# Another common order of steps for five engines, with GpSimd's weight splits and additions moved

### What does this kernel compute?

```python
emb = layernorm(x) + ctx
q, k, v = emb @ wq + bq, emb @ wk + bk, emb @ wv + bv
ek, ew = exp(k - max_k), exp(w - max_w)            # w: pos_bias inside a band of 32
y = sigmoid(q) * (ew @ (ek * v)) / (ew @ ek)
a = layernorm(y @ wo + bo + emb) * gamma + beta
x = x + tanh(g_xattn) * (layernorm(relu(a @ w1 + b1) @ w2 + b2 + a) * gamma + beta)
xf = layernorm(x)
topk_scores, topk_idx = top_k(xf @ gate_w.T, 2)    # 8 experts
total_probs = sum(one_hot(topk_idx) * softmax(topk_scores))
h1, h2 = split(xf @ w12[e].T)                      # for every expert e
x = x + tanh(g_ffn) * sum_e total_probs[e] * (silu(h1) * h2) @ w3[e].T
```

### Which lines change?

Only the numbers of the places change; every engine does the same instructions in another order. GpSimd now comes to low part 0 and to three of the four additions of beta ahead of "z1 stats" 0, to low parts 1 to 5 between "z1 stats" 1 and 2, and to low parts 6 and 7 between gathers 5 and 6. The lines that bear on the order around these:

```diff
-    "x stats": (0, 1, 9, 14),
+    "x stats": (0, 1, 9, 21),
-    "keys and values": (7, 8, 19, 20),
-    "query": (12, 13, 40, 42),
-    "key maximum": (21, 22, 28, 29),
-    "ekv": (24, 27, 30, 31),
-    "x + beta": (26, 44, 45, 50),
-    "aft": (36, 43, 64, 68),
-    "y": (41, 52, 79, 81),
+    "keys and values": (5, 6, 29, 31),
+    "emb": (7, 8, 23, 32),
+    "key maximum": (11, 15, 40, 41),
+    "query": (13, 18, 48, 49),
+    "aft": (19, 36, 63, 64),
+    "ekv": (20, 26, 45, 46),
+    "x + beta": (33, 35, 42, 66),
+    "y": (37, 47, 60, 68),
...
-    "z1 stats": (62, 63, 84, 86),
-    "n1": (66, 69, 85, 88),
+    "z1 stats": (53, 56, 84, 86),
+    "n1": (57, 58, 85, 87),
...
-    "scores": (124, 138),
-    "top 2": (128, 139),
-    "route": (130, 160),
+    "scores": (127, 138),
+    "top 2": (130, 136),
+    "route": (132, 181),
...
-WEIGHTS_AT = {"band": 4, "exp": 10, "ew": 11, "gate low": 34, "order": 67, "rank": 144, "inverse": 152, "owners": 167}
+WEIGHTS_AT = {"band": 4, "exp": 10, "ew": 12, "gate low": 52, "order": 59, "rank": 143, "inverse": 151, "owners": 166}
-HI_AT = [23, 35, 38, 39, 53, 57, 58, 59]
-LO_AT = [32, 37, 46, 47, 48, 77, 78, 82]
-IN_AT = [112, 120, 126, 127, 142, 143, 147, 148, 155, 156, 166, 247, 255, 257, 276, 277]
+HI_AT = [22, 24, 34, 38, 39, 50, 70, 71]
+LO_AT = [30, 62, 75, 78, 79, 82, 228, 229]
+IN_AT = [114, 115, 116, 131, 141, 148, 150, 156, 157, 161, 163, 249, 250, 259, 260, 267]
-GATHER_AT = [133, 149, 151, 153, 198, 199, 202, 205, 206, 220, 221, 229, 250, 251, 258]
-CHUNK_AT = [165, 170, 175, 186, 197, 207, 222, 227]
-BLOCK_IN_AT = [172, 173, 179, 181, 183, 189, 194, 200, 208, 212, 217, 224, 228, 232, 236]
+GATHER_AT = [123, 128, 134, 145, 146, 173, 234, 236, 243, 245, 261, 262, 263, 268, 269]
+CHUNK_AT = [165, 168, 174, 184, 194, 208, 216, 225]
+BLOCK_IN_AT = [169, 170, 177, 180, 187, 191, 196, 201, 204, 210, 213, 218, 223, 227, 233]
```

More of the change, by code:

```diff
@@ L66 @@
 STEP_AT = {
-    "x stats": (0, 1, 9, 14),
-    "emb transposed": (2, 3, 16, 18),
-    "emb": (5, 6, 15, 17),
-    "keys and values": (7, 8, 19, 20),
-    "query": (12, 13, 40, 42),
-    "key maximum": (21, 22, 28, 29),
-    "ekv": (24, 27, 30, 31),
-    "ek and ekv transposed": (25, 33, 54, 55),
-    "x + beta": (26, 44, 45, 50),
-    "aft": (36, 43, 64, 68),
-    "y": (41, 52, 79, 81),
-    "emb + bo": (49, 51, 60, 61),
-    "attention": (56, 65, 80, 87),
-    "z1 stats": (62, 63, 84, 86),
-    "n1": (66, 69, 85, 88),
@@ L82 @@
[L82 to L92, removed]
-    "scores": (124, 138),
-    "top 2": (128, 139),
-    "route": (130, 160),
-    "probs transposed": (137,),
-}
@@ L99 @@
-WEIGHTS_AT = {"band": 4, "exp": 10, "ew": 11, "gate low": 34, "order": 67, "rank": 144, "inverse": 152, "owners": 167}
-HI_AT = [23, 35, 38, 39, 53, 57, 58, 59]
-LO_AT = [32, 37, 46, 47, 48, 77, 78, 82]
-IN_AT = [112, 120, 126, 127, 142, 143, 147, 148, 155, 156, 166, 247, 255, 257, 276, 277]
-HID_AT = [119, 122, 132, 135, 140, 141, 145, 154, 159, 164, 168, 252, 254, 256, 273, 274]
-OUT_AT = [131, 136, 146, 150, 161, 162, 163, 246, 249, 253, 259, 260, 266, 267, 280, 281]
-SUM_AT = [157, 158, 169, 248, 262, 263, 272, 283]
@@ L107 @@
-GATHER_AT = [133, 149, 151, 153, 198, 199, 202, 205, 206, 220, 221, 229, 250, 251, 258]
-CHUNK_AT = [165, 170, 175, 186, 197, 207, 222, 227]
-BLOCK_IN_AT = [172, 173, 179, 181, 183, 189, 194, 200, 208, 212, 217, 224, 228, 232, 236]
-BLOCK_HID_AT = [171, 174, 178, 184, 185, 192, 193, 201, 210, 215, 216, 223, 233, 237, 238]
-BLOCK_T_AT = [176, 182, 187, 190, 196, 203, 209, 213, 218, 225, 230, 234, 239, 241, 243]
-BLOCK_OUT_AT = [180, 188, 191, 195, 204, 211, 214, 219, 226, 231, 235, 240, 242, 244, 245]
@@ L113 @@
-Y_GATHER_AT = [261, 264, 265, 268, 269, 270, 279, 282]
-ROWS_AT = [271, 278]
+    "x stats": (0, 1, 9, 21),
+    "emb transposed": (2, 3, 27, 28),
+    "keys and values": (5, 6, 29, 31),
+    "emb": (7, 8, 23, 32),
+    "key maximum": (11, 15, 40, 41),
+    "query": (13, 18, 48, 49),
+    "ek and ekv transposed": (14, 25, 54, 55),
+    "emb + bo": (16, 17, 43, 44),
+    "aft": (19, 36, 63, 64),
+    "ekv": (20, 26, 45, 46),
+    "x + beta": (33, 35, 42, 66),
+    "y": (37, 47, 60, 68),
+    "attention": (51, 61, 76, 80),
@@ new lines @@
+    "z1 stats": (53, 56, 84, 86),
+    "n1": (57, 58, 85, 87),
+    "a": (65, 67, 88, 96),
+    "a + b2": (69, 81, 92, 105),
+    "feed forward 0": (72, 74, 97, 98),
+    "feed forward 1": (73, 77, 100, 101),
+    "feed forward 2": (83, 93, 102, 112),
+    "z2 stats": (89, 91, 106, 118),
+    "z2 times gamma": (90, 95, 107, 121),
+    "x1": (94, 99, 117, 122),
+    "xf": (103, 104, 120, 129),
+    "xf low": (108, 109, 113, 264),
+    "xf transposed": (110, 111, 126, 133),
+    "scores": (127, 138),
@@ new lines @@
+    "top 2": (130, 136),
+    "route": (132, 181),
+    "probs transposed": (139,),
+}
+WEIGHTS_AT = {"band": 4, "exp": 10, "ew": 12, "gate low": 52, "order": 59, "rank": 143, "inverse": 151, "owners": 166}
+HI_AT = [22, 24, 34, 38, 39, 50, 70, 71]
+LO_AT = [30, 62, 75, 78, 79, 82, 228, 229]
+IN_AT = [114, 115, 116, 131, 141, 148, 150, 156, 157, 161, 163, 249, 250, 259, 260, 267]
+HID_AT = [119, 124, 125, 135, 140, 144, 152, 154, 158, 159, 167, 242, 252, 253, 254, 275]
+OUT_AT = [137, 142, 147, 149, 160, 162, 164, 244, 251, 255, 256, 257, 265, 266, 277, 283]
@@ new lines @@
+SUM_AT = [153, 155, 175, 246, 247, 248, 272, 281]
+GATHER_AT = [123, 128, 134, 145, 146, 173, 234, 236, 243, 245, 261, 262, 263, 268, 269]
+CHUNK_AT = [165, 168, 174, 184, 194, 208, 216, 225]
+BLOCK_IN_AT = [169, 170, 177, 180, 187, 191, 196, 201, 204, 210, 213, 218, 223, 227, 233]
+BLOCK_HID_AT = [171, 172, 182, 183, 188, 192, 197, 200, 205, 209, 214, 219, 222, 230, 235]
+BLOCK_T_AT = [176, 178, 186, 190, 193, 198, 203, 206, 211, 215, 220, 224, 232, 237, 239]
+BLOCK_OUT_AT = [179, 185, 189, 195, 199, 202, 207, 212, 217, 221, 226, 231, 238, 240, 241]
@@ L115 @@
+Y_GATHER_AT = [270, 271, 273, 274, 278, 279, 280, 282]
+ROWS_AT = [258, 276]
 HID_SLOTS = 4
```

### What did one profiled run look like?

One profiled execution on the slowest core, in us unless ns is written; L12 is line 12 of the kernel. 1 busy time (PEld: TensorE's weight loads), 2 busy tenths in 40 slices (PEclk: granted clock), 3 DMA queues, 4 the chain that ended last, 5 costly groups with the idle time before them and its releaser, 6 DMA issues.

```text
span 120.5 us, 2049 instructions
## 1 busy us (share of the span) xinstructions
PE 108.8 (90%) x588; PEld 85.5 (71%) x588; DVE 83.3 (69%) x285; ACT 61.9 (51%) x154; POOL 49.1 (41%) x64
## 2 busy tenths in 40 slices
PE   5689799996999999999999998699999987999960
PEld 5577578983999779886768554478888865574640
DVE  0879899988966856997889986833435220629982
ACT  0254769949955689437241125347768662130400
POOL 1449145999424422420000077677710000377600
PEclk9999999999999999999999999999999999999997
DMA  3899992000000000002029812113894111012114
GB/s 102 241 292 288 377 421 120 5 0 3 0 0 0 0 5 0 0 0 90 0 71 308 317 33 68 44 59 77 85 60 95 44 45 50 22 48 61 44 24 174
DMA packets 8075, 11.06 MB, mean 92 GB/s; under 512 B 1416, under 2 KB 5512, under 8 KB 8064
## 3 DMA queue, kind: packets, MB, share of 16 engines
q1 hardware_dynamic: 6464, 8.87, 21.7%
q0 software_dynamic: 736, 1.51, 8.2%
q10 hardware_dynamic: 864, 0.56, 1.7%
HBM read 9.14 MB, written 1.79 MB: 91 GB/s over the span
## 4 chain that ended last, share of the span: by engine, by line
issue 29%; PE 28%; POOL 18%; DMA 11%; DVE 6%; SPq 3%; ACT 2%; POOLq 1%
POOL hr L433 9%; PE bank L1062 6%; PE bank L1076 6%; DMA ex<-experts_in 6%; POOL ex_lo L418 4%; POOL yg L440 3%; DMA cx<-ctx_in 3%; PE bank L987 3%; PE bank L989 3%; PE bank L988 3%; DMA yg<-y_dram,pos_id 2%; POOL x L425 2%; PE bank L1074 2%; PE bank L1226 1%; ACT n L833 1%
## 5 line engine op out<-in xcount | busy, mean ns | idle before, releaser
L433 POOL DMA_INDIRECT hr<-xf_dram,row_id x15 | 14.5, 964 | 19.6 <-DVE row_id L683 15.4
L925 ACT ACTIVATE hid<-bank 128x512 f32<-128x512 f32 (+1 forms) x17 | 9.6, 571 | 19.8 <-PE bank L989 13.6
L412 POOL TENSOR_TENSOR rstd<-ve,mhalf 128x2 f32<-128x2 f32 x16 | 11.0, 693 | 18.7 <-DVE ve L502 18.4
L1226 PE MATMUL bank<-hid,ex 128*128 128x512 f32 (+1 forms) x36 | 15.4, 549 | 0.3 <-DVE hid L724 0.3
L440 POOL DMA_INDIRECT yg<-y_dram,pos_id x8 | 7.6, 950 | 18.4 <-DMA y_dram<-ys 16.3
L724 DVE TENSOR_TENSOR hid<-hid,bank 128x512 f32<-128x512 f32 (+1 forms) x17 | 10.9, 652 | 5.5 <-PE bank L989 3.7
L987 PE MATMUL bank<-xfT_hi,ex_hi 128*128 128x512 f32 x32 | 14.4, 451 | 0.0
L706 DVE TENSOR_TENSOR bhid<-bhid,bank 128x256 f32<-128x256 f32 x15 | 6.3, 421 | 9.3 <-ACT bhid L904 9.1
L989 PE MATMUL bank<-xfT_hi,ex_lo 128*128 128x512 f32 x32 | 12.6, 393 | 0.0
L988 PE MATMUL bank<-xfT_lo,ex_hi 128*128 128x512 f32 x32 | 12.5, 391 | 0.0
L418 POOL TENSOR_TENSOR ex_lo<-ex,ex_hi 128x512 fp32r<-128x512 f32 x8 | 10.0, 1270 | 5.6 <-ACT ex_hi L822 5.6
(11 more groups left out here) (146 smaller groups left out, 247.8 us busy)
## 6 DMA issues: line engine op xcount, KB each, us to landing
ex<-experts_in SPq DMA_DIRECT2D x4, 768.0 KB, 9.2
pall<-p_dram SPq DMA_DIRECT2D x8, 256.0 KB, 4.8
x<-x_in SPq DMA_DIRECT2D x4, 128.0 KB, 3.0
cx<-ctx_in SPq DMA_DIRECT2D x4, 128.0 KB, 3.6
w<-w_in SPq DMA_DIRECT2D x2, 256.0 KB, 4.2
y_dram<-kv SPq DMA_DIRECT2D x8, 64.0 KB, 2.4
y_dram<-ys SPq DMA_DIRECT2D x7, 64.0 KB, 1.5
wa<-wa_in SPq DMA_DIRECT2D x1, 256.0 KB, 3.7
```

The source lines that it names most:

```text
L412: pool.tensor_tensor(rstd[:, norm, tok(b)], ve[:, norm, tok(b)], mhalf[:, :], ALU.pow).then_inc(rstd_done[norm], 1)
L433: pool.indirect_dma_start(gathered(j), None, xf_dram[:, :], bass.IndirectOffsetOnAxis(row_id[:, j:j + 1], 0)).then_inc(ld_chunk[j // CHUNK ...
L1226: mm = pe.matmul(y_bank(v, i)[:, tokens], ex[:, v, cut], hid[:, u % HID_SLOTS, tokens], start=(c == 0), stop=(c == ECH - 1))
```

### How long did it take before?

| | us |
|---|---|
| median of three runs | 122.42 |
| lowest, highest | 122.26, 123.65 |
| the profiled execution's own time | 122.23 |
| its span in the profile | 120.5 |

### What did the forecast say?

VectorE bounds work ahead of the ranking until about 28 us, TensorE afterwards; routed blocks then wait for GpSimd's row gathers. Sum: 122.4 - 2.0 + 3.5 - 1.7 = 122.2 us; predicted 122.0 us, range 119.4 to 124.6.

### What happened to the run time?

The edit cost 0.89% of the run time.

| | before | changed |
|---|---|---|
| median, us (22 runs each) | 122.25 | 123.37 |
| ratio to before, 95% interval | | 1.0089 (1.0074 to 1.0104) |
| the profiled execution's own time, us | 122.23 | 123.10 |
| its span, us | 120.5 | 121.4 |
| mean granted TensorE clock in it | 0.993 | 0.986 |

What follows compares the result with a forecast made beforehand.

Steps and rivals of the forecast that it cites:

- The front: Work ahead of the row gathers: first normalisation about 1 us earlier, rank 1 us earlier, so gathers start about 2 us earlier.
- the 1 us forecast: First normalisation, net of ScalarE's wait for expert weights: expected about 1 us earlier.
- Moving one unit behind the rank: Unit in 5, six products, moves behind the rank: rank up to 1.7 us earlier, 1 us counted.
- ScalarE's wait for expert weights: Ahead of the last keys ScalarE waits for high parts 0, 1 and 4; may take back 0.5 to 1 us.
- Its reason: Ahead of the first z1 statistics, GpSimd's splits slowed VectorE: about 1 us of its path, 0.3 us on the deviations' input.
- The late splits: Splits 6 and 7 behind gather 5 delay the first routed block, which waits for all eight low parts: 3.5 us late.
- The recovery: In the routed blocks, rows of blocks 0 to 5 have landed: 1 to 2 us come back, 1.7 us in the sum.

### Why was the prediction wrong?

The forecast was a change of -0.2 us (as worked out; the time put down was 122.0 us): the front 2.0 us earlier, the first routed block 3.5 us later against the gathers, and 1.7 us of that coming back in the blocks behind. The kernel became 1.1 us slower by the medians (122.25 to 123.37 us, ratio 1.0089, 1.0074 to 1.0104). It stayed inside the range, but on the other side of the time before.

**The main cause.** Two of GpSimd's weight splits, 6 and 7, stand behind the sixth row gather, and TensorE's first routed block waits for all eight. TensorE idles for 1.62 us until the last of them is done, and its granted clock then falls to 0.56 for 3.6 us. With these two splits alone put ahead of the gathers the new order took 120.49 us, 1.0% less than the kernel before (ratio 0.9898, 0.9838 to 0.9959); with these two alone put behind the sixth gather in the old order the kernel took 126.68 us (+3.8%, 3.25% to 4.33%). By the traces of the new order with the two splits late and early, their place costs 2.7 us of the span (121.4 for 118.7): the first block starts 1.47 us later (76.77 for 75.30), and the part from there to the first work behind the blocks is 1.15 us longer (25.54 for 24.39), by the lower clock. The rest of the new order gains 1.8 us (120.5 to 118.7).

**The front, forecast 2.0 us earlier: right in kind, 2.7 measured.** Gather 0 starts at 66.50 us instead of 69.21. The first dense unit starts 0.93 us earlier (48.01 for 48.94), near the 1 us forecast. Moving one unit behind the rank gave its whole length, 1.4 us by six products 0.23 us apart, where 1 us had been counted (the rank comes at 59.76 for 62.16); the last 0.3 us lies between rank and gather 0. ScalarE's wait for expert weights ahead of the last keys, for which 0.5 to 1 us had been taken off, cost nothing that the trace shows: VectorE does not idle ahead of these keys, and ScalarE starts on them at 18.93 us, 0.03 us after VectorE's bias for them is done.

**Its reason, half right.** VectorE was indeed held by splits: in the kernel before a 128x1 operation lasted 1.20 us instead of 0.22, until the split that began 0.09 us ahead of it (at 15.73 us) was done at 17.00 us, and the input of the reciprocal deviations lasted 0.46 us instead of 0.17, until another was done. By the Trainium skill, "SBUF — State Buffer", section "Who interferes with whom", a VectorE instruction with two SBUF inputs contends with a GpSimd instruction that reads SBUF, over a shared port pair that works as an exclusive lock, and one with at most one such input, outside the two-port modes, does not. The trace agrees for the first of the two: that operation reads kneg and cols, both in SBUF, while the split reads SBUF too, and reciprocals of 128x128, with one such input, lasted 0.95 us beside three splits, as elsewhere. In which mode the second ran no run shows. Four splits, 1 to 4, went behind this place, not five as the forecast had it: number 5 ran behind the reciprocal deviations before too, from 27.85 us on. But putting these four back to that place in the new order, with splits 6 and 7 early, added 0.37 us by the medians and nothing that the intervals show. By these figures their place is a small part of the front's gain; the unit moved behind the rank is the largest.

**The late splits, forecast 3.5 us: the number right, but not all of it theirs.** From gather 0 to the first block 10.27 us pass instead of 6.76, set by six gathers and two splits, as forecast. With the two splits early it is still 8.05 us: TensorE then works without a gap until the first transposes of rows at 73.67 us and waits 1.02 us behind them, where the old order had six products to do. So late splits make 2.2 us of the 3.5, and of the front's gain no more than 0.67 us would have reached the first block without them (75.30 for 75.97).

**The recovery, forecast 1.7 us: the step that failed.** From the first block to the first work behind the blocks 25.54 us pass, against 25.42 before: nothing came back. The forecast had the size of this term wrong, and left out the clock, which took away what there was of it.

The clock's part is shown by nine products of zeros that kept TensorE busy in the idle stretches and left the wait as it was: the granted clock stayed up, this part took 24.40 us, and the kernel 122.23 us, as much as the kernel before (ratio 1.0001, 0.9985 to 1.0017), beside 123.33 for the changed kernel on the same chip. TensorE idles as long in this part with and without them (0.72 and 0.71 us), but is busy for 23.68 instead of 24.83 us. So the new order does win back 1.0 us among the blocks, and the lower clock takes 1.1 to 1.3 us away.

The size: in the kernel before TensorE idles for 1.79 us in all in this part, so 1.7 us could come back there only if nearly all of that went. 0.75 us of it is a wait for rows at 78.37 us. That wait goes when the first block comes later against the gathers; it is gone too in the old order with the two splits late, where 1.04 us of idle time are left. The rest, some 0.3 us, goes with the new order of the block steps: two waits for ScalarE in the last blocks (0.17 and 0.29 us) are in both traces of the old order and in none of the new. The 1.0 us is there too when the splits are early and the first block follows gather 0 after 8.05 us, so the further 2.2 us of lateness win nothing more, where the forecast expected the lateness to be made up in part.

The forecast counted TensorE's idle time as lost once. It was paid a second time, in the speed of the work behind it: without that, the sum -2.7 + 3.5 - 1.0 would be -0.2 us. That this is just the change that was forecast is luck: the front gave 0.7 us more than forecast, and the recovery 0.7 us less.

### What carries over to other kernels?

When work is moved behind something an engine does later, look for who waits for all of it: here one wait for all eight splits made two late ones cost 2.7 us, while GpSimd had stood idle for 13.3 us just ahead (that place itself was not tried). Price an idle stretch that a change puts ahead of dense TensorE work twice, as the wait and as a possible stretch at half clock behind it. When gains and losses of an order balance, undo the one suspicious placement alone: it turned 0.9% slower into 1.0% faster.

### What did the runs show of the hardware?

The clock fell behind short idle stretches that were not even whole: 1.41 us, two transposes, 1.62 us, then products 0.43 us apart and a granted clock of 0.56 over 3.6 us. Single idle stretches left it at 1.00: 1.02 us ahead of the first block with the splits early, 0.75 us among the blocks of the kernel before, and even 1.78 us in a second trace of the changed kernel, up to 11.10 us, with the clock at 1.00 from there to 14 us. So the length of one stretch alone does not tell, and what does is open. The Trainium skill, "TensorE: Matmul & The Clock Gate", section "HAM oscillation — how this bites in real kernels", tells of a like pattern, work that starts at the lower clock each time after a wait, there for a DMA; the trace agrees in kind, by the spacing of 0.43 instead of 0.23 us. Here it does not seem to happen in every execution: in three of ten of the changed kernel in one series, and one of twenty in the other, the mean clock was 0.996 or more, and these took 121.9 to 122.1 us like the kernel before.
